# Two fused graph passes that keep their semaphores until the program ends

### What does this kernel compute?

```python
def gcn_conv(h, W, b):
    m = (h @ W)[src] * norm[:, None]
    return jax.ops.segment_sum(m, dst, num_segments=n) + b
x1 = gcn_conv(x, W1, b1)
x1 = x1 / jnp.maximum(jnp.linalg.norm(x1, axis=-1, keepdims=True), 1e-12)
x2 = gcn_conv(x1, W2, b2)
return x2 + x
...
x = x + _L0_gnn_ref(_layernorm(x, axis=-1), ...)
x = x + _L0_ffn_ref(_layernorm(x, axis=-1)[None], ...)[0]
```

### What does the change do?

The two passes of the near branch no longer take their semaphores from `cleared_semaphores`, which clears and frees them at the stage's end and then puts a barrier for all engines. They enter theirs into the context of the whole program, so the numbers are not used again and nothing is cleared. The other branch is as before, and so is each block's own end, with SyncE's waits on the last stores.

```diff
+def lasting_semaphores(nc, ctx):
+
+    return lambda name: ctx.enter_context(nc.semaphore(name))
...
 def first_conv(nc, m, near):
...
-        new_semaphore = cleared_semaphores(nc, ctx)
+        new_semaphore = lasting_semaphores(nc, m.lasting) if near else cleared_semaphores(nc, ctx)
...
 def second_conv(nc, m, near):
...
-        new_semaphore = cleared_semaphores(nc, ctx)
+        new_semaphore = lasting_semaphores(nc, m.lasting) if near else cleared_semaphores(nc, ctx)
...
         near = nc.values_load(m.near[0:1, 0:1], min_val=0, max_val=1)
+        m.lasting = ctx
         with nc.If(near == 1):
             first_conv(nc, m, True)
             second_conv(nc, m, True)
```

### What does the profiler show before the change?

How to read it: one execution, slowest core, us unless ns; L and a number is a source line. 1 busy time by engine, 2 the same in 40 slices (tenths; PEclk the granted TensorE clock), 3 DMA queues, 4 the chain that set the end, 5 groups by cost and what they waited for, 6 DMA issues and landing times. The chain is left out here.

```text
span 3899.2 us, 101820 instructions
## 1 busy us (share of the span) xinstructions
PE 3726.2 (96%) x21719; PEld 3062.5 (79%) x21720; DVE 3310.3 (85%) x9223; ACT 2237.4 (57%) x7655; POOL 2391.0 (61%) x3169
## 2 busy tenths in 40 slices
PE   3899979999999996999999999999999989999999
PEld 2899968888888884666666666666666679999999
DVE  8999979999999996999999999999999745555555
ACT  0577746666666664666666666666666623333333
POOL 0677767788788865666666666666666423333333
PEclk9999989999999997999999999999999979999999
DMA  1788868888888874444444444444444358887886
GB/s 27 228 262 263 264 211 274 273 275 275 272 275 273 274 248 159 162 163 156 161 157 164 155 163 155 163 161 162 162 161 162 130 200 280 280 280 280 281 279 231
DMA packets 436678, 828.59 MB, mean 213 GB/s; under 512 B 32131, under 2 KB 335491, under 8 KB 411396
## 3 DMA queue, kind: packets, MB, share of 16 engines
q1 hardware_dynamic: 398852, 723.88, 54.8%
q0 software_dynamic: 37632, 102.81, 8.9%
HBM read 465.85 MB, written 360.71 MB: 212 GB/s over the span
## 5 line engine op out<-in xcount | busy, mean ns | idle before, releaser
L1664 PE MATMUL tokens_n<-weights_n,y 128*128 128x512 f32 x1564 | 735.3, 593 | 0.0
L1912 POOL TENSOR_TENSOR o_base<-o_x,b_out 128x256 f32<-128x256 f32 x392 | 276.7, 735 | 477.4 <-DVE o_out L1922 448.6
L1082 PE MATMUL agg_n<-got_n,hot_n 128*128 x2352 | 541.5, 380 | 26.8 <-DMA got_n<-messages,src_now_n 23.0
L1442 POOL TENSOR_TENSOR weights_n<-expd_n,inv_total_n 128x512 f32<-128x512 f32 x392 | 456.7, 1165 | 117.3 <-DVE inv_total_n L1537 117.1
L1903 ACT ACTIVATE o_hi<-o_turned 128x512 fp32r<-128x512 f32 x392 | 234.1, 597 | 501.3 <-PE o_turned L1891 501.3
L1082 PEld LDWEIGHTS agg_n<-got_n,hot_n 128*128 128x128 f32 x2352 | 447.2, 190 | 90.5 <-issue 29.8
L1928 DVE TENSOR_TENSOR o_lo<-o_turned,o_hi 128x512 fp32r<-128x512 f32 x392 | 271.4, 692 | 261.9 <-ACT o_hi L1903 261.9
L1628 PE MATMUL agg_n<-got_hi_n,hot_n 128*128 x1176 | 454.0, 416 | 37.4 <-DVE got_n L1519 37.4
L1403 ACT ACTIVATE expd_n<-logits_n,neg_top_n 128x64 f32<-128x64 f32 x1568 | 463.7, 307 | 0.0
L1425 POOL DMA_INDIRECT got_n<-messages,src_now_n x392 | 401.4, 1024 | 96.3 <-issue 59.1
L974 POOL DMA_INDIRECT got_n<-messages,src_now_n x392 | 408.4, 1042 | 84.2 <-issue 57.3
(11 more groups left out here) (195 smaller groups left out, 10214.1 us busy)
## 6 DMA issues: line engine op xcount, KB each, us to landing
slice_weights<-weights_n SPq DMA_DIRECT2D x98, 1024.0 KB, 4.0
o_weights<-slice_weights SPq DMA_DIRECT2D x98, 1024.0 KB, 5.9
t_rows<-in_x SPq DMA_DIRECT2D x98, 512.0 KB, 4.6
messages<-t_out SPq DMA_DIRECT2D x98, 512.0 KB, 3.2
own_n<-messages SPq DMA_DIRECT2D x98, 512.0 KB
base_n<-in_x SPq DMA_DIRECT2D x98, 512.0 KB, 4.8
messages<-out_n SPq DMA_DIRECT2D x98, 512.0 KB, 3.2
z<-base_n SPq DMA_DIRECT2D x98, 512.0 KB, 3.5
```

Of the source, the lines that this page charges most:

```text
L1082: done = pe.matmul(agg[:, j, :], hot[:, b * SLOTS + j, n, :], got[:, bass.ds(k, 1), :].rearrange("p a d -> p (a d)"), start=n == 0, stop=n ...
L1442: pool.tensor_tensor(heads(weights[:, b, j, :]), heads(expd[:, j % 2, :]), per_head(inv_total[:, j % 2, :]), ALU.mult).then_inc(weights_ok, 1)
L1664: done = pe.matmul(tokens[c][:, :], m.y[0:rows, b % 2, j, c * P:(c + 1) * P], weights[0:rows, b, j, :], start=at == 0, stop=at == last_tile)
```

### What were the times without the change?

| | us |
|---|---|
| time, median of 3 runs | 3907.61 |
| lowest and highest run | 3903.53, 3910.19 |
| the profiled execution's own time | 3901.08 |
| its span in the profile | 3899.2 |
| TensorE matmuls busy | 3726.2 (96%) |
| VectorE busy | 3310.3 (85%) |
| GpSimd busy | 2391.0 (61%) |
| ScalarE busy | 2237.4 (57%) |

### What happened to the run time?

New time over old: 0.998, so close to no change.

The changed kernel takes 3897.07 us (median of 20 runs, 3890.4 to 3901.17), the kernel before 3904.42 us over as many (3897.61 to 3910.19). The ratio is 0.998, with a 95% interval of 0.9974 to 0.9987: 7.35 us by the medians, 7.9 us by the means (3904.53 less 3896.63 is 7.90, with a standard error of 0.88 from the two spreads of 2.84 and 2.73; a spread here is a standard deviation). On which chips these 20 and 20 runs were made is not on record.

The account below looks back on a forecast made before the run. The kernel was taken as bound by two long passes over 98 groups, untouched inside; 2.5 + 2.5 = about 5 us of 3907.6 would go at two seams, giving 3902.5 us, range 3897 to 3909.

Parts of the forecast that it names:

- That only the seams count, and not the loops: Two long passes over 98 groups: nothing inside their loops is touched; all taken out of a seam comes off the end.
- The two terms of the sum, 2.5 us for each seam: Clear and barrier: 2 to 2.9 us go at the first seam, some 2.5 us at the second; sum about 5 us.
- the term that failed: Behind both seams: what is taken out comes off the end, with no further gain counted; fills of the second pass stay.
- the other 6.5 us of the second seam: Between second pass and mixing: of 9.0 us, 6.5 put down to leaving the branch, jumping over the other's code; stays.
- the forecast's way to a slower end: Code behind both seams fetched less favourably, above all at the jump: 3909 us, or 3919 with 0.1 us lost per group.

### Why was the prediction right or wrong?

Forecast was a gain of about 5 us, to 3902.5 us with a range of 3897 to 3909, and three chances in four for a change of no more than 0.2%. The measured median, 3897.07 us, is just inside that range at its lower end, but the medians lie 7.35 us apart and the ratio of 0.998 (0.9974 to 0.9987) leaves out 1. The direction and the place were right, the size was not. Of the 5.4 us by which the measured time lies below the forecast one, 3.2 are no error of the reasoning: the forecast started from 3907.61 us, the median of three runs of the kernel before, and 20 runs gave 3904.42.

**The main cause.** Two stages of the program no longer end with the clearing of their semaphores and a barrier behind it, at points where every engine stands still. These pauses, the seams, are 0.78 us shorter between the two passes and 1.36 us between the second pass and the mixing. That comes off the end, and more with it, as the work that starts up behind each seam reaches its first store sooner by more than the shorter pause. Of the 2.1 us of the pauses themselves the clearing accounts for 0.95 us, the barriers for 0.70 and the place of the code for the other 0.5. With the mixing left out of both kernels the changed one was 4.5 us faster (standard error 0.9), and their traces put 1.6 us of it at the first seam and 2.8 at the second, start-up included. With the first seam alone changed the kernel was 4.6 us faster by the means, with the second alone 5.3 (standard error 1.2 each), against the kernel before on the same chip. A part of the start-up is TensorE's clock, which falls to 1.2 GHz in each seam: behind the second seam, without the mixing, it was back 5.9 us after the output stage's first transposes before the change and 3.6 us after it, and the work up to the first store took 1.0 us less. This explains 4.5 of the 7.9 us; the rest is open, as said below.

**That only the seams count, and not the loops: right.** From the first store of the output to the end the two traces take 729.83 and 729.80 us. A kernel in which only the code of the branch that is not taken was changed took 3904.62 us against 3905.07.

**The two terms of the sum, 2.5 us for each seam: too large for what they named.** The step subtracted a store's landing time and half a microsecond for the block's end, put all the rest, 2.9 us at the first seam, down to clear, barrier and first instructions, and let 2 to 2.9 of it go. With clear and barrier gone 6.15 us remain between the issue of the last store and VectorE's first instruction, where 6.92 were. Keeping the barrier alone gives 0.34 us to it and 0.44 to the clear; at the second seam 0.36 and 0.51. Where the other 2.1 us of the 2.9 are is only known in part. The DMA traffic of the last stores goes on to about 1474.9 us, some 4.1 us after the last one's issue and not 3.5, as windows of before show (the last two numbers are the DMA share and GB/s):

```profile
1474.00:1475.00 1.00, 0.00 (x0) 0.00 (x0) 0.00 (x0) 0.00 (x0) 0.00 (x0) 0.50 0.86 336
1475.00:1476.00 1.00, 0.00 (x0) 0.00 (x0) 0.00 (x0) 0.00 (x0) 0.00 (x0) 0.50 0.00 0
```

That is 0.6 us of it. At the second seam the store landed in 3.9 us, as assumed (4.0). So the landing times were nearly right; the remainder of a subtraction was priced as if it were the thing that the change removes.

**What the sum left out: the term that failed.** Two shortened pauses were priced by their own length, as if what follows ran the same; what the start-up behind them gains was put at nothing without a reason. The first seam is 0.78 us shorter, yet the first store of weights comes 1.7 us sooner after it (means of four traces with the clear and five without, 64.70 and 63.04 us). Of the 0.9 us on top some 0.5 lie in the gathers ahead of TensorE's first matmul and 0.4 behind it. The second is 1.4 us shorter, and the first store of the output comes 2.8 us sooner in the kernels without mixing. The two errors, direct terms too large (5 us where the seams gave 2.1) and no term for what follows, partly cancel: 5 us forecast, 4.5 us so explained. That is luck.

**That the other 6.5 us of the second seam stay: right but for half a microsecond.** VectorE's idle time there was 13.93 us before and 13.39 us when the same instructions ran with only the code of the other branch changed. So where the code lies has a price at the jump, and here it fell, where the forecast's way to a slower end had it rise. That the rest of that pause is the jump out of the branch was never tested.

**What stays open.** Between the 7.9 us by which the means of the whole kernels differ (standard error 0.9) and the 4.5 us without mixing (0.9) are 3.4 us, with a standard error of 1.3. One place for them is the mixing, where the clock comes back in some executions and not in others: in six traces of complete kernels it took 25.9 to 33.9 us. In the two profiled executions that the study began with it was 29.95 and 25.90 us, which is the largest single piece of their 8.4 us. But in 48 mixings run behind 13.7 or 12.3 us of idle time, the lengths before and after the change, the means were 30.1 and 29.8 us. So the shorter idle time was not shown to be what shortens the mixing. Nor is it excluded, since in none of the repeated mixings did the clock stay at 1.2 GHz throughout, as it did in four of the six complete kernels. Another source is the chips: the same kernel before had a mean of 3905.34 us on one chip (33 runs) and 3897.98 us on another (9 runs), 7.4 us apart (standard error 1.4). In the traces that difference lies ahead of the first seam, up to the first pass's last store: 1471.0 to 1472.5 us in four traces of the first chip, 1463.5 and 1466.1 in two of the second. There the two profiled executions before and after differ by only 0.6 us, so it is no explanation of these two, but may be one of the means. The 7.9 and the 4.5 us come from different sets of runs, the chips of the first are not on record, and no run has the complete kernels before and after side by side on one known chip. The 3.4 us may be partly chance, partly chips, or come from the clock in the mixing; the runs do not decide.

### What carries over to other kernels?

A pause of all engines can cost more than its length. Add what the work that starts up behind it loses, at the lower clock and in its first transfers, and read it at a fixed point further on, such as a store, and over several traces. Price what a change removes by a run that removes one part (clear alone, barrier alone), not by what is left when other terms have been subtracted. When two traces differ most in a short stage whose clock differs, repeat that stage inside one kernel and get dozens of draws from one trace before a cause is put to it; then check that the repeated stage shows the same states as the original. For differences of 0.2%, run both kernels on the same chip: one kernel's mean differed by as much between two chips.

### What did the runs show of the hardware?

Clearing a stage's semaphores cost 0.44 and 0.51 us, and a barrier of all five engines 0.34 and 0.36 us, at a point where all wait. VectorE's idle time at the jump out of the branch was 13.93 us or 13.4 us for the same instructions, depending on where the code lay. TensorE's clock can stay at 1.2 GHz for a whole mixing of small matmuls although the engine is busy: in one trace for 26.1 of 30 us at a clock of 0.50 throughout. The same 96 matmul records were busy for 26.4 us at a mean clock of 0.56 and for 20.2 us at 0.71. The same kernel's mean time was 7.4 us longer on one chip than on another, of 3.9 ms. Without the mixing, the spread of a 3.9 ms kernel's single executions fell from 3.3 us to 1.3 and 1.6 us (33 runs, and five of each kernel).
